# The one-hots of a rank group in a graph kernel's edge sort: four tensor_scalars, or one tensor_tensor

## The chip, the cores and the metric

The kernel runs on one core of a Trainium2 chip. The metric is the device time of one execution in microseconds (us). Three timed runs of the kernel before took 6225.29, 6235.85 and 6241.93 us; their median, 6235.85 us, stands for it below.

## The reference, cut to what matters

A graph of 12500 nodes (128 features each) and 200000 edges goes through two stages, each added to the node features and layer-normalised:

```python
msg = h[src] @ W_msg.T + b_msg + edge_embed[type]        # per edge
messages = segment_sum(msg, dst, 12500)                  # sum over a node's edges
x = layernorm(x + gru_cell(messages, x))
# then three graph layers, of the form
agg = segment_sum(f(h[edge_index[1]], edge_attr), edge_index[0], 12500)
h = relu(batchnorm(agg @ w1 + b1)) @ w2 + b2
x = layernorm(x + h)
```

The edges arrive sorted by `dst`. The sums of the three layers go over `src`, so the kernel first sorts the edges by their `src` (by blocks of 128 nodes, 98 blocks in all), on the chip. The change lies in that sort alone.

## The kernel before, in words

Three stages follow one another: the sort (`sort_vector`, `sort_tensor`, `sort_scalar`, `sort_sync` and the first loop of `quick_gpsimd`), the first network stage (`first_*`), and three graph layers (`layer_*`). Each engine runs its own list of instructions in order, and the order is written out by hand in Python loops; semaphores tie the lists together. No planner moves anything.

The edges lie as 1563 tiles of 128 edges, an edge to a partition. The sort walks through 25 windows of 64 tiles. The tiles of a window (with some at its borders that are ranked twice) are handled in groups of `GT` = 4 tiles, 451 groups in all: 18 in window 0, 20 in each of windows 1 to 14, 16 in each of windows 15 to 23, 9 in the last. For a group the kernel finds each edge's rank, that is how many edges of the same block came before it:

- VectorE makes four one-hots (`rank_onehot`, line 1976): for each tile, 98 fp16 values per partition that say which block the edge belongs to. It compares a row of 98 block numbers (`IOTM`, shifted by -200) with the tile's key (`KEY`, one fp32 number per edge). The keys of a window are written once, by `window_keys`. The row of numbers is laid out as 7 rows of 14.
- TensorE multiplies them (`ranks_tensor`): with a triangle of ones (line 2703, 392 columns), with ones to add earlier tiles of the group to later ones (line 2705, 294, 196 and 98 columns), and with the carry of the group before (line 2709, 392 columns). The result, 4 x 98 counts in PSUM, is `r`.
- VectorE copies the last tile's counts as the next group's carry (line 2052), multiplies the counts by the one-hots into `PRD` (line 2053), makes the one-hots of the group two further on, and sums `PRD` over the 98 blocks (line 2065). The one-hot buffer `OH` exists three times, the PSUM bank and `PRD` twice.
- When a window is ranked, `window_places` turns ranks into row addresses (its last line is 1968), and GpSimd writes each tile's 128 records of 80 bytes to DRAM with an indirect DMA (line 3017), a tile at a time. Before each four tiles of a window it waits until the ranks of the next window have come as far (`ranked_beside`, a wait for line 2053), and for the landing of earlier writes.

From window 4 on, 375 units of other work are laid between the rank groups, 18 to a window (`UNIT_AT`): for up to four cells each, VectorE makes two kinds of one-hots (lines 2028 and 2034), TensorE multiplies them (lines 2725, 2733, 2750), ScalarE copies the results (lines 2457, 2461), and SyncE issues a transposing DMA and stores. They stand in the same in-order lists of VectorE and TensorE as the rank groups.

`BIG` in the rows is one large SBUF buffer, out of which `OH`, `KEY`, `PRD`, `RECA` and most small tiles of the sort are cut.

Of the kernel before, what the change touches and what calls it, by code (L numbers as in the profile page):

```python
# [7 lines left out]
F16 = mybir.dt.float16  # L8
# [7 lines left out]
P = 128  # L16
N = 12500
NB = 98
# [9 lines left out]
GT = 4  # L28
# [534 lines left out]
def general(nc, ctx, kept, used, gathers, x, dst, src, typ, ea, wmsgT, wihT, whhT, emb, bmsg, bih, bhh, encT, w1a, w1b, w2, pv, out):  # L563
# [61 lines left out]
    dw = carve(DR[:, 4060:])  # L625
    OH = [dw(248).bitcast(BF16)[:, 0:W5 * NBIN].rearrange("p (c b) -> p c b", b=NBIN) for _ in range(4)]
    PRD = [dw(W5 * NBIN).rearrange("p (c b) -> p c b", b=NBIN) for _ in range(2)]
# [117 lines left out]
    def sort_vector(v, S, st):  # L745
# [68 lines left out]
        for q in range(NG5):  # L814
# [3 lines left out]
            v.wait_ge(S.hot.sem, S.hot.base + W5 * (q + 1))  # L818
            v.tensor_tensor(PRD[q % 2], R, OH[q % 4], ALU.mult).then_inc(S.prod.sem, 1)
            if q + 2 < NG5:  # L820
# [738 lines left out]
def program(nc, x, dst, src, typ, ea, wmsgT, wihT, whhT, emb, bmsg, bih, bhh, encT, w1a, w1b, w2, pv, out):  # L1559
    ctx = ExitStack()  # L1560
    with ctx:
        def sb(name, shape, dt=F32, into=ctx):
            return into.enter_context(nc.sbuf_tensor(name, shape, dt))
# [35 lines left out]
        IOTA = sb("IOTA", [P, P])  # L1599
# [22 lines left out]
        front = ExitStack()  # L1622
# [22 lines left out]
        RZ = MTB[:, 2, 0:1024].bitcast(F32).rearrange("p (a b) -> p a b", a=2)  # L1645
        DD = MTB[:, 2, 1024:2048].bitcast(F32).rearrange("p (a b) -> p a b", a=2)
        XPS = sb("XPS", [P, 3, 4, 3, P], BF16, front)
        IOTM = sb("IOTM", [P, 7, NB // 7 + 2], F16, front)
        I258 = sb("I258", [P, 3, 88], F16, front)
        BRR = Y[0:1, 0, :, :].rearrange("p a b -> p (a b)")  # L1650
        front.close()
# [16 lines left out]
        big = carve(BIG2)  # L1668
# [4 lines left out]
        POSF = big(CP)  # L1673
        POSI = big(C).bitcast(I32)
        MK = [big(80) for _ in range(2)]
        KEY = [big(80) for _ in range(2)]
        RNK = [big(80) for _ in range(2)]
        TW = [big(80) for _ in range(3)]
        RI = [big(80).bitcast(I32) for _ in range(3)]
        OH = [big(GT * NB // 2).bitcast(F16).rearrange("p (c b) -> p c b", b=NB) for _ in range(3)]  # L1680
        PRD = [big(GT * NB).rearrange("p (c b) -> p c b", b=NB) for _ in range(2)]
        EAR = [big(64 * 16).rearrange("p (c w) -> p c w", w=16) for _ in range(2)]
        RECA = [big(64 * RW).rearrange("p (c w) -> p c w", w=RW) for _ in range(3)]
# [9 lines left out]
        MST = [mst0[:, 512 * i:512 * (i + 1)].bitcast(BF16).rearrange("p (k c) -> p k c", c=P) for i in range(4)]  # L1693
        CAR = big(NB).bitcast(F16).rearrange("p (a b) -> p a b", a=2)
        SELH = big(64).bitcast(F16)
        I132 = big(69).bitcast(F16).rearrange("p (a b) -> p a b", a=3)
        TRIH = big(64).bitcast(F16)
        ONEH = big(64).bitcast(F16)
        TMPI = recs0[:, 0:C].bitcast(I32)
# [54 lines left out]
        hot = sem("rank_onehots")  # L1754
        rank = sem("ranks")
        prod = sem("rank_products")
# [97 lines left out]
        def setup_vector(v):  # L1854
            def own(instr):
                instr.then_inc(*dve.inc())

            v.memset(NULA, 0.0).then_inc(*consts.inc())
            v.wait_ge(consts.sem, 1)
            v.memset(NULA[:, :, 1:2], -1.0).then_inc(*consts.inc())  # L1860
            v.memset(NULA[:, :, 0:1].bitcast(I32), 512 * J).then_inc(*consts.inc())
            own(v.memset(PADX[:], 0.0))
            v.memset(ONE[:], 1.0).then_inc(*consts.inc())
            v.memset(EP[:], EPS).then_inc(*consts.inc())
            v.memset(ZER[:], 0.0).then_inc(*consts.inc())
            v.memset(ONEH, 1.0).then_inc(*consts.inc())
            v.wait_ge(iotas.sem, 7)
            v.tensor_scalar(TRIH, DIF[:], 0.0, None, ALU.is_ge).then_inc(*consts.inc())
            v.tensor_scalar(IDN[:], DIF[:], 0.0, None, ALU.is_equal).then_inc(*consts.inc())
            v.tensor_scalar(SELH, DIF[:, P - 1:P].broadcast_to([P, P]), 0.0, None, ALU.is_equal).then_inc(*consts.inc())  # L1870
            own(v.tensor_scalar(IOTM[:, :, 0:NB // 7], IOTA[:, 0:NB].rearrange("p (a b) -> p a b", a=7), -200.0, None, ALU.add))
            own(v.tensor_copy(IOTH[:], IOTA[:]))
            own(v.memset(B16[:, C:CP], float(NB)))
            own(v.memset(DJ[:, C:CP], 0.0))
            v.wait_ge(idx_head.sem, 32)
            block, sb, rel = (TMPI[:, HEAD * i:HEAD * (i + 1)] for i in range(3))
            own(v.tensor_scalar(block, SRCi[:, 0:HEAD], 7, None, ALU.logical_shift_right))
            own(v.tensor_scalar(sb, DSTi[:, 0:HEAD], 9, None, ALU.logical_shift_right))
            own(v.tensor_scalar(rel, SRCi[:, 0:HEAD], 127, None, ALU.bitwise_and))
            v.wait_ge(dve.sem, dve.total)  # L1880
            own(v.tensor_copy(B16[:, 0:HEAD], block))
            own(v.tensor_copy(DJ[:, 0:HEAD], sb))
            v.tensor_copy(RELS[:, 0:HEAD], rel).then_inc(*consts.inc())
            v.tensor_scalar(V17[:, 0:1], DIF[0:17, 0:1], 0.0, None, ALU.is_equal).then_inc(*consts.inc())
            v.tensor_scalar(V17[:, 1:2], DIF[0:17, 0:1], -16.0, None, ALU.is_equal).then_inc(*consts.inc())
            v.wait_ge(consts.sem, CONST_ALL)
            own(v.tensor_tensor(V17[:, 2:3], V17[:, 0:1], V17[:, 1:2], ALU.add))
# [37 lines left out]
        def window_keys(v, w):  # L1925
            mk, key, sl = MK[w.q % 2][:, 0:w.n], KEY[w.q % 2][:, 0:w.n], slice(w.lo, w.hi)
            if w.dense:
# [42 lines left out]
        def rank_onehot(v, w, i):  # L1970
            g = w.g0 + i
            if g >= 3:
                v.wait_ge(rank.sem, g - 2)
            for c in range(GT):
                at = GT * i + c
                got = v.tensor_scalar(OH[g % 3][:, c, :], IOTM[:, :, 0:NB // 7], KEY[w.q % 2][:, at:at + 1], None, ALU.is_equal)  # L1976
            got.then_inc(*hot.inc())

        def cell_attrs_rest(v, b):
            mine = RECS[b.half % 2][:, 0:b.js, b.at:b.at + b.w, 2:19]  # L1980
# [56 lines left out]
        def sort_vector(v):  # L2037
            window_keys(v, WIN[0])
            rank_onehot(v, WIN[0], 0)
            rank_onehot(v, WIN[0], 1)  # L2040
            for w in WIN:
                for i in range(w.groups):
                    g = w.g0 + i
                    if i == 2 and w.q < 24:
                        window_keys(v, WIN[w.q + 1])
                    if g - 1 in XAT:
                        x_rest(v, XAT[g - 1])
                    if g - 2 in XAT:
                        x_low(v, XAT[g - 2])
                    v.wait_ge(rank.sem, g + 1)  # L2050
                    if CARRY[g][0]:
                        v.tensor_copy(CAR[:, g % 2, :], PS[g % 2][:, (GT - 1) * NB:GT * NB]).then_inc(*car.inc())  # L2052
                    v.tensor_tensor(PRD[g % 2], PS[g % 2][:, 0:GT * NB].rearrange("p (c b) -> p c b", b=NB),
                                    OH[g % 3][:, :, :], ALU.mult).then_inc(*prod.inc())
                    if i + 2 < w.groups:
                        rank_onehot(v, w, i + 2)
                    elif w.q < 24:
                        rank_onehot(v, WIN[w.q + 1], i + 2 - w.groups)
                    if w.q == 0 and 1 <= i < 7:
                        keys_vector(v, i - 1)  # L2060
                    for m in UNIT_AT[g]:
                        for ahead in units_ahead(m):
                            cells_vector(v, ahead)
                    v.wait_ge(prod.sem, g + 1)
                    v.tensor_reduce(RNK[w.q % 2][:, GT * i:GT * i + GT], PRD[g % 2], X, ALU.add).then_inc(*dve.inc())
                    for x in PIECES:
                        if x.w is w and x.b == GT * (i + 1):
                            window_places(v, x)
                if w.q == 1:
                    order_vector(v)  # L2070
            for m in UNIT_REST:
                for ahead in units_ahead(m):
                    cells_vector(v, ahead)
            for m in range(len(UNITS), len(UNITS) + 4):
                for y, u, pair, n in sums_after(m):
                    cell_attr_sums(v, y, u, pair, n)
# [618 lines left out]
        def ranks_tensor(t, w, i):  # L2695
            g = w.g0 + i
            r = PS[g % 2][:, 0:GT * NB].rearrange("p (c b) -> p c b", b=NB)
            oh = OH[g % 3]
            t.wait_ge(hot.sem, g + 1)
            if g >= 2:  # L2700
                t.wait_ge(prod.sem, g - 1)
            fresh = i == 0 and w.fresh
            t.matmul(r, TRIH, oh[:, :, :], start=True, stop=False, skip_group_check=True)
            for c in range(GT - 1):
                got = t.matmul(r[:, c + 1:GT, :], ONEH, oh[:, c, :].unsqueeze(1).broadcast_to([P, GT - 1 - c, NB]),
                               start=False, stop=fresh and c == GT - 2, skip_group_check=True)
            if not fresh:
                t.wait_ge(car.sem, CARRY[g - 1][1])
                got = t.matmul(r, SELH, CAR[:, (g - 1) % 2, :].unsqueeze(1).broadcast_to([P, GT, NB]),  # L2709
                               start=False, stop=True, skip_group_check=True)  # L2710
            got.then_inc(*rank.inc())
# [748 lines left out]
```

## Time and profile before

| what | value |
|---|---|
| timed runs | 6225.29, 6235.85, 6241.93 us |
| profiled execution, span (first to last instruction) | 6981.5 us |
| VectorE busy | 3769.9 us (54%) |
| TensorE busy | 5386.3 us (77%) |
| ScalarE busy | 3302.5 us (47%) |
| GpSimd busy | 4213.9 us (60%) |
| mean granted TensorE clock | 0.859 of full speed |

The page gives no time of the profiled execution beside its span; 6981.5 us is its own time as far as it is known, 745.6 us over the median of the timed runs. Busy time is the union of an engine's instructions; a wait is put down to what ended last before it. "Remote" is a wait for which the trace has no releaser among the core's instructions, "issue" one in which the engine waited for nothing that the profile shows.

### The profile page before, as it was taken

The numbers are of one execution on the slowest core, as the hardware profiler recorded it, in microseconds if no ns is written. First come the engines' busy times: TensorE is split into PE (matmuls) and PEld (weight loads), VectorE is DVE, ScalarE is ACT, GpSimd is POOL, SyncE is SP. The second block draws the span as 40 slices with busy tenths as digits, with TensorE's granted clock in tenths as the row PEclk, the third lists the DMA queues.
The fourth block names the chain that finished last, engine by engine and source line by source line (L and its number), as shares of the span: only waits on it lengthen the run. The fifth ranks groups of instructions, "written<-read, shape, count | busy, mean of one in ns | idle before, by whom it ended". The sixth has DMA issues, their size and how long they took to land.

```text
span 6981.5 us, 88118 instructions
## 1 busy us (share of the span) xinstructions
PE 5386.3 (77%) x26429; PEld 3361.9 (48%) x26429; DVE 3769.9 (54%) x14165; ACT 3302.5 (47%) x4432; POOL 4213.9 (60%) x4243
## 2 busy tenths in 40 slices
PE   4376767676766764666676999999898998898998
PEld 1133333333333322333344666666666666666666
DVE  8576767777766754455566444443333333444443
ACT  1164545555655641122122666665555554554554
POOL 5655555555555556666631666666676666666665
PEclk5588988888988985677776999999999999999999
DMA  7165556556655652333323666667666667666665
GB/s 250 48 144 129 140 121 138 127 134 136 157 127 127 148 138 76 98 101 102 100 78 121 188 190 185 194 196 220 184 186 179 190 191 217 184 184 174 177 185 148
DMA packets 1068177, 1066.40 MB, mean 153 GB/s; under 512 B 494051, under 2 KB 784501, under 8 KB 1067701
## 3 DMA queue, kind: packets, MB, share of 16 engines
q1 hardware_dynamic: 889573, 782.05, 40.1%
q0 software_dynamic: 178128, 278.65, 16.0%
q8 instruction: 220, 3.60, 0.2%
q14 instruction: 256, 2.10, 0.1%
HBM read 747.21 MB, written 216.68 MB: 138 GB/s over the span
## 4 chain that ended last, share of the span: by engine, by line
PE 44%; another core or an unknown queue 6%; DVE 4%; issue 4%; ACT 2%; DMA 1%; SPq 0%; DVEq 0%; ACTq 0%
PE ps L2965 27%; PE ps L2935 4%; PE ps L2848 2%; PE ps L2899 2%; PE ps L2809 2%; PE ps L2810 1%; DVE BIG L2197 1%; PE ps L2909 1%; PE ps L2910 1%; PE ps L2811 1%; ACT MSR L2575 1%; DVE MSR L2258 0%; PE ps L2812 0%; PE ps L2914 0%
## 5 line engine op out<-in xcount | busy, mean ns | idle before, releaser
L3051 POOL DMA_INDIRECT GL<-h_gathered,IDXA x2058 | 2112.6, 1027 | 1227.7 <-issue 568.5
L2965 PE MATMUL ps<-MSR,HP 128*128 128x512 f32 (+1 forms) x9000 | 2375.0, 410 | 174.9 <-ACT MSR L2575 71.2
L3017 POOL DMA_INDIRECT rec_q<-BIG x1563 | 1513.7, 968 | 1156.2 <-issue 473.6
L2575 ACT CAST MSR<-MS 128x1024 fp32r<-128x1024 uint8 (+1 forms) x1500 | 1491.8, 1028 | 1272.9 <-PE ps L2965 820.3
L2965 PEld LDWEIGHTS ps<-MSR,HP 128*128 128x128 f32 x9000 | 1675.6, 195 | 624.9 <-issue 168.5
L2750 PE MATMUL ps<-MTB,XPS 128*128 128x512 bf16 x4410 | 1312.2, 416 | 1.1 <-DMA XPS<-x_parts 0.8
L2258 DVE CAST MSR<-MS 128x1024 fp32r<-128x1024 uint8 (+1 forms) x750 | 522.6, 699 | 1236.7 <-PE ps L2965 738.5
L2457 ACT CAST MT<-ps 128x512 uint16<-128x512 f32 x735 | 427.4, 582 | 959.2 <-remote 633.3
L2461 ACT CAST MTB<-MT 128x1024 bf16<-128x1024 uint8 x735 | 767.9, 1045 | 64.8 <-PE ps L2750 10.3
L3033 POOL DMA_INDIRECT BIG<-x_parts,SRCq x611 | 582.8, 954 | 341.5 <-issue 164.4
L2750 PEld LDWEIGHTS ps<-MTB,XPS 128*128 128x128 bf16 x4410 | 439.7, 103 | 248.7 <-issue 68.1
L2935 PE MATMUL ps<-GL,SL 128*128 128x384 bf16 (+1 forms) x2058 | 456.0, 338 | 8.9 <-issue 7.3
L2709 PE MATMUL ps<-BIG 128*128 128x392 f16 x435 | 165.2, 380 | 354.4 <-DVE BIG L2052 269.1
L2733 PE MATMUL ps<-BIG 128*128 128x256 bf16 x738 | 215.5, 293 | 286.8 <-DVE BIG L2034 83.7
L2034 DVE TENSOR_SCALAR BIG<-I,BIG 128x258 bf16<-128x258 f16 x982 | 335.0, 399 | 188.3 <-remote 162.5
L2197 DVE TENSOR_SCALAR BIG<-IO,DREL 128x256 bf16<-128x256 f16 x1579 | 352.7, 299 | 94.2 <-remote 84.6
L2239 DVE TENSOR_SCALAR SL<-IOTH,RELA 128x128 bf16<-128x128 f16 x2058 | 387.1, 263 | 0.0
L1976 DVE TENSOR_SCALAR BIG<-IOTM,BIG 128x98 f16<-128x98 f16 x1804 | 346.5, 254 | 0.0
L2809 PE MATMUL ps<-WE,BIG 10*128 10x512 f32 x196 | 166.3, 940 | 197.7 <-ACT XMT L2522 158.8
L2052 DVE CAST BIG<-ps 128x98 f16<-128x98 f32 x435 | 109.6, 252 | 306.9 <-remote 288.0
L2733 PEld LDWEIGHTS ps<-BIG 128*128 128x128 bf16 x738 | 77.6, 105 | 395.7 <-issue 179.7
L2935 PEld LDWEIGHTS ps<-GL,SL 128*128 128x128 bf16 x2058 | 154.7, 98 | 229.3 <-issue 166.2
(248 smaller groups left out, 6244.4 us busy)
## 6 DMA issues: line engine op xcount, KB each, us to landing
MS<-counts SPq DMA_DIRECT2D x1080, 256.0 KB
counts<-BIG SPq DMA_DIRECT2D x360, 256.0 KB
XPS<-x_parts SPq DMA_DIRECT2D x192, 384.0 KB
GL<-h_gathered,IDXA POOLq DMA_INDIRECT x2058
rec_q<-BIG POOLq DMA_INDIRECT x1563
rec_q<-BIG SPq DMA_DIRECT2D x44, 490.0 KB, 10.4
HTI<-h_cols SPq DMA_DIRECT2D x72, 256.0 KB
h_dense<-PCL SPq DMA_DIRECT2D x30, 512.0 KB
```

The lines of the kernel that those rows point to most:

```text
L2197: got = v.tensor_scalar(hot[:, i, :], IO256[:, :], DREL[:, GT * q + i:GT * q + i + 1], None, ALU.is_equal)
L2239: got = v.tensor_scalar(SL[:, r % LR, i, :], IOTH[:, :], RELA[:, q + i:q + i + 1], None, ALU.is_equal)
L2258: v.tensor_copy(MSR[:, g % RM, :, 0:w].rearrange("p t (c s) -> p t c s", s=P), MSB[:, i % MR, 0:4 * w].rearrange("p (c h s t) -> p h t c s ...
L2457: s.copy(MT[:, m % 3, 512 * i:512 * (i + 1)].bitcast(U16), PS[PAIR[(p0 + i) % 2]][:, :]).then_inc(*mt_out.inc())
L2461: s.copy(MTB[:, m % 3, 1024 * i:1024 * (i + 1)], MT[:, m % 3, 512 * i:512 * (i + 1)].bitcast(U8)).then_inc(*mtb.inc())
L2575: s.copy(MSR[:, g % RM, :, 0:w].rearrange("p t (c s) -> p t c s", s=P), MSB[:, i % MR, 0:4 * w].rearrange("p (c h s t) -> p h t c s", h=2, ...
L2750: got = t.matmul(PS[6 + x.j % 2][:, :], XPS[:, x.load % 3, i, part, :], MTB[:, m % 3, 512 * i:512 * (i + 1)], start=4 * x.u + i + part == ...
L2935: got = t.matmul(bank[:, 0:w], SL[:, r % LR, i, :], GL[:, r % LR, i, 0:w], start=at + i == 0, stop=at == 1 and i == TS[1] - 1, skip_group_ ...
L2965: got = t.matmul(bank[:, 0:w], HP[:, d, part, :], MSR[:, g % RM, d % 2, 0:w], start=d + part == 0, stop=lay > 0 and d + part == BD, skip_g ...
L3017: g.indirect_dma_start(out=RAd, out_offset=bass.IndirectOffsetOnAxis(ap=POSI[:, c:c + 1], axis=0), in_=RECA[q % 3][:, c - a, :], in_offset ...
L3033: g.indirect_dma_start(out=XG[:, r % QR, i, 0:3 * P], out_offset=None, in_=XPd, in_offset=bass.IndirectOffsetOnAxis(ap=SRCi[:, GT * q + i: ...
L3051: g.indirect_dma_start(out=GL[:, r % LR, i, 0:3 * P], out_offset=None, in_=HGd[lay], in_offset=bass.IndirectOffsetOnAxis(ap=IDXA[:, a + i: ...
```

## The change

The four instructions of line 1976 become one. It reads a constant `BINS` in which each of the 98 shifted block numbers stands four times, and the four keys of the group repeated for each block; its output, and so `OH`, now has the tile as its innermost index (98 x 4 in place of 4 x 98). The keys are stored as fp16 in place of fp32. `BINS` takes 196 words of `BIG`; `IOTM` goes, and `I132`, a constant of the units, moves out of `BIG` into its place. The readers of `OH`, the product in line 2053 and the matmuls of `ranks_tensor`, read it through a rearranged view, in which neighbouring elements lie four fp16 (8 bytes) apart.

```diff
-        IOTM = sb("IOTM", [P, 7, NB // 7 + 2], F16, front)
+        I132 = sb("I132", [P, 3, 46], F16, front)
...
-        KEY = [big(80) for _ in range(2)]
+        KEY = [big(40).bitcast(F16) for _ in range(2)]
...
-        OH = [big(GT * NB // 2).bitcast(F16).rearrange("p (c b) -> p c b", b=NB) for _ in range(3)]
+        OH = [big(GT * NB // 2).bitcast(F16).rearrange("p (b c) -> p b c", c=GT) for _ in range(3)]
...
-        I132 = big(69).bitcast(F16).rearrange("p (a b) -> p a b", a=3)
+        BINS = big(GT * NB // 2).bitcast(F16).rearrange("p (b c) -> p b c", c=GT)
...
-            own(v.tensor_scalar(IOTM[:, :, 0:NB // 7], IOTA[:, 0:NB].rearrange("p (a b) -> p a b", a=7), -200.0, None, ALU.add))
+            own(v.tensor_scalar(BINS[:, :, :], IOTA[:, 0:NB].unsqueeze(2).broadcast_to([P, NB, GT]), -200.0, None, ALU.add))
...
-            for c in range(GT):
-                at = GT * i + c
-                got = v.tensor_scalar(OH[g % 3][:, c, :], IOTM[:, :, 0:NB // 7], KEY[w.q % 2][:, at:at + 1], None, ALU.is_equal)
-            got.then_inc(*hot.inc())
+            keys = KEY[w.q % 2][:, GT * i:GT * i + GT].unsqueeze(1).broadcast_to([P, NB, GT])
+            v.tensor_tensor(OH[g % 3][:, :, :], BINS[:, :, :], keys, ALU.is_equal).then_inc(*hot.inc())
...
                     v.tensor_tensor(PRD[g % 2], PS[g % 2][:, 0:GT * NB].rearrange("p (c b) -> p c b", b=NB),
-                                    OH[g % 3][:, :, :], ALU.mult).then_inc(*prod.inc())
+                                    OH[g % 3].rearrange("p b c -> p c b"), ALU.mult).then_inc(*prod.inc())
...
-            oh = OH[g % 3]
+            oh = OH[g % 3].rearrange("p b c -> p c b")
```

## Rows read from the trace of the kernel before

**Rows 1.** Span and mean granted TensorE clock of the core.
```profile
core 0: 6981.5 us, clock 0.859
```

**Rows 2.** Busy time by engine in windows 4 to 24 of the sort (columns named).
```profile
core 0: us, PE busy (x) PEld busy (x) DVE busy (x) ACT busy (x) POOL busy (x), PEclk, DMA share, GB/s
...
303.00:2620.00 2317.00, 1606.15 (x9161) 822.97 (x9161) 1648.37 (x6341) 1244.70 (x1638) 1292.92 (x1342) 0.85 0.59 135
```

**Rows 3.** GpSimd's scatter, whole sort: durations, then its waits (us, times).
```profile
L3017 POOL DMA_INDIRECT rec_q<-BIG x1563: 952/958/1733, 22.7 to 2674.4; - x196
...
  issue: 473.6, 1350
  DMA rec_q<-BIG: 260.7, 139
  DVE BIG L2053: 212.6, 58
  DVE BIG L1968: 209.3, 16
```

**Rows 4.** Waits of VectorE put down to "remote": us, times, longest (17 rows).
```profile
DVE BIG L2052 <- remote: 288.0, 73, 12.1
...
DVE BIG L2034 <- remote: 162.5, 43, 13.1
DVE WE L2034 <- remote: 102.1, 29, 13.3
...
DVE PC L1994 <- remote: 59.0, 6, 16.9
...
DVE BIG L2053 <- remote: 1.0, 1, 1.0
```

**Rows 5.** One such wait in order of time: start us, us, instruction, idle before.
```profile
226.09 0.51 PE L2709 MATMUL ps<-BIG 128*128 128x392 f16 x1 [8.34 <-issue]
...
236.97 0.26 DVE L2052 CAST BIG<-ps 128x98 f16<-128x98 f32 x1 [9.30 <-remote]
```

**Rows 6.** VectorE's work of one rank group, in order of time.
```profile
1204.54 0.56 DVE L2053 TENSOR_TENSOR BIG<-ps,BIG 128x392 f32<-128x392 f32 x1
1205.01 0.77 DVE L1976 TENSOR_SCALAR BIG<-IOTM,BIG 128x98 f16<-128x98 f16 x4
1205.70 0.55 DVE L2065 TENSOR_REDUCE BIG<-BIG 128x4 f32<-128x392 f32 x1
```

**Rows 7.** VectorE by line and shape, 0 to 2620 us: busy us, mean ns.
```profile
L1976 DVE TENSOR_SCALAR BIG<-IOTM,BIG 128x98 f16<-128x98 f16 x1804 | 346.5, 254 | 0.0
L2028 DVE TENSOR_SCALAR BIG<-BIG 128x132 bf16<-128x132 f16 x1104 | 233.5, 274 | 0.5
...
L1918 DVE TENSOR_TENSOR RT<-Y,PC 128x512 f32<-128x512 f32 x24 | 16.4, 683 | 15.9 <-ACT PC L2477 13.9 <-issue 2.0
...
L1954 DVE TENSOR_SCALAR BIG<-BIG 128x80 int32<-128x80 int32 x13 | 2.6, 204 | 0.5
L2018 DVE TENSOR_SCALAR BIG<-BIG 128x104 int32<-128x104 int32 x7 | 1.8, 257 | 0.0
...
L1954 DVE TENSOR_SCALAR BIG<-BIG 128x64 int32<-128x64 int32 x9 | 1.8, 197 | 0.3
L2018 DVE TENSOR_SCALAR BIG<-BIG 128x92 int32<-128x92 int32 x7 | 1.7, 244 | 0.0
```

**Rows 8.** The same in the layers, for a cast that reads every second byte.
```profile
L2258 DVE CAST MSR<-MS 128x1024 fp32r<-128x1024 uint8 x720 | 509.6, 710 | 1193.0 <-PE ps L2965 702.8 <-issue 281.2 <-remote 161.8
```

**Rows 9.** TensorE by line and shape, 303 to 2620 us.
```profile
L2705 PE MATMUL ps<-BIG 128*128 128x294 f16 x371 | 111.1, 299 | 0.0
...
L2705 PE MATMUL ps<-BIG 128*128 128x98 f16 x371 | 79.0, 213 | 0.0
```

**Rows 10.** VectorE, then GpSimd, at the same moment, in order of time.
```profile
1212.36 0.86 DVE L1982 TENSOR_TENSOR BIG<-BIG 128x680 f32<-128x680 f32 x1
...
1212.56 1.49 POOL L3017 DMA_INDIRECT rec_q<-BIG  x1 [0.30 <-issue]
```

## The prediction, before the result was known

> **What bounds the kernel now.** I read the span first [rows 1]: 6981.5 us, with nothing known around it, against a median of 6235.85. All durations below come from that profiled execution, which is 745.6 us longer than the runs that count, so a gain read from it must be brought down to them.
>
> The change touches the sort alone. It ends with the last scatter of GpSimd, which runs from 22.7 to 2675.4 us [rows 3]; nothing of the next stage starts before. So I read GpSimd's own account of these 2652.7 us: 1563 writes of 968 ns mean make 1513 us, and its waits are 473.6 (issue, 0.30 us between two writes), 260.7 for landings of its own writes, 212.6 for line 2053 (the ranks of the next window have not come far enough) and 209.3 for line 1968 (the window's places are not ready; 17.3 of it lies ahead of the first write). The reader is to see that some 405 us of the sort are waits for VectorE's rank loop, and that without them a window of 64 tiles would cost GpSimd 64 x (968 + 303) ns = 81 us, and 92 with its share of the landings.
>
> VectorE is 71% busy in windows 4 to 24, TensorE 69% [rows 2]. VectorE's idle time there is mostly "remote" [rows 4]. One of them in order of time [rows 5]: line 2709, whose result line 2052 needs, is over at 226.6 us, and line 2052 starts at 236.97, in a stretch where nothing in the program stands between them. Such waits, which no instruction ends, sum to 1139.0 us on VectorE (17 rows, of which the sort's four large ones make 611.6). I take them to be what makes the profiled execution longer. If the 745.6 us divide as these waits do, 611.6/1139.0 of it, 400 us, belong to the sort, and in a timed run it lasts about 2275 us. Of the 400 I give the 2317 us of windows 4 to 24 [rows 2] their share of the sort's time, 2317/2653, so 350, which leaves 1967 us for the 1342 instructions of GpSimd there, nearly all of them writes (21 windows of 64 tiles), 94 us to a window. That is the point of the case: VectorE's rank loop with the units takes about 94 us a window in a timed run, and GpSimd's own floor is 81 to 92. The two run almost abreast.
>
> **The change part by part.**
>
> *Removed:* 1804 tensor_scalars. In a group, from the first one's start to the next instruction's start is 1205.70 - 1205.01 = 0.69 us [rows 6].
>
> *Added:* 451 tensor_tensors of 392 fp16 elements with both inputs in SBUF. The trace has none of this kind. Upper end: one element a cycle, as in line 1918, 683 ns for 512 [rows 7]. Line 2053 with 392 takes 0.56 and its successor starts 0.47 after it [rows 6], so about 0.09 of a duration overlaps. The fixed part of line 1918 is 683 - 512/0.96 = 150 ns; 150 + 408 = 558, less 0.09 = 0.47 us. Lower end: two elements a cycle, which the fp16 one-hots do now (98 to 132 elements cost 20 ns, 0.59 ns an element [rows 7]); 150 + 204 = 354, less 0.09 = 0.27 us. All operands are two bytes wide and run with step 1 innermost, like the present one-hots, so I take 0.27. Gain for VectorE: 0.42 us a group, 189 us in 451 groups (0.22 and 99 at the upper end).
>
> *Moved to another layout:* three readers of `OH` now step 8 bytes between elements. Line 2053 reads it on VectorE. Upper end: line 2018 steps 80 bytes and pays (257 - 244)/12 = 1.08 ns an element, where line 1954, with neighbours, pays (204 - 197)/16 = 0.44 [rows 7]: at least half the rate. At half the rate line 2053 grows by 392 x 1.04 = 0.41 us a group, which eats the gain. Lower end: nothing, as in line 2258, which reads every second byte and takes 710 ns for 1024 elements [rows 8], two a cycle. Eight bytes is nearer to two than to eighty; I take nothing.
>
> The Trainium skill has two rules here that do not agree. "Vector Engine (DVE) Microarchitecture Reference", section 5.2 Measured stream behaviour on trn2, wants runs of two adjacent 4-byte words for the full rate and gives about 0.65 cycle an element otherwise: by it line 2053 would pay 0.27 us (estimate from that page) and the gain shrink to 0.15. "Advanced Engine Details and Errata", section "Memory Cachelines", wants two hits on a 16-byte line, which a step of 8 bytes gives: by it line 2053 pays nothing. No row here has an 8-byte step, so neither is settled.
>
> TensorE reads the same layout in lines 2703 and 2705: 392 + 588 = 980 columns a group, at (299 - 213)/196 = 0.44 ns a column [rows 9]. Lower end nothing; upper end, half the rate, 0.43 us more a group. Line 2709 reads `CAR`, which is unchanged. I take nothing, for the same reason.
>
> *Small parts.* `BINS` is filled once with 392 elements, at most 0.4 us more at the start, and four one-hots of the first piece give that back. `KEY` as fp16: 25 writes, same elements; nothing either way within 1 us. `I132` moves, with the same elements and steps: nothing.
>
> *GpSimd beside the new instruction.* A write of line 3017 takes 958 ns in the median, 1.49 us where a two-input tensor_tensor of 0.86 us ran beside it [rows 10]. Its mean is 968, so all such stretches together cost 10 ns x 1563 = 16 us, for some 146 long instructions of this kind (lines 1918, 1923, 1982, 1986), 0.11 us each at most. The new ones are 0.35 long and 451: between nothing and 0.11 x 0.35/0.8 x 451 = 22 us. I take 5.
>
> The Trainium skill ("VectorE: DVE Perf Modes", section "Two Vector instructions with no wait between them") says that the second of two SBUF inputs comes through a read interface shared with GpSimd. The old one-hots have one tensor input. By that rule this item is a cost and the sign agrees with rows 10.
>
> *What of it is on the path.* In windows 0 to 2 GpSimd is behind the ranks anyway. In windows 3 to 24 (393 groups) VectorE gets 393 x 0.42 = 165 us shorter, 8.4 us for a window of 20 groups, 6.7 for one of 16. In the profiled execution it could all come out of the 405 us of waits. In a timed run 94 us a window can fall only to what is late next, which is GpSimd at 81 to 92; the landings it waits for overlap its waits for VectorE in part, so I put it at 91.5. That is 2.5 us a window, 21 windows: 52 us, less the 5 above, plus 1 at the start: about 47. Forecast: 6236 - 47 = 6189 us. For the profiled execution of the changed kernel, with its longer waits, I expect the sort to end some 100 us earlier.
>
> **The rivals.**
>
> *GpSimd is the bound in timed runs.* If a somewhat larger part of the 745.6 us lay in the sort, VectorE's loop is under GpSimd's 92 us and the gain is hidden. For it: in the profile GpSimd is 56% busy and waits only 0.3 us before most writes; against it: the 405 us of waits for VectorE. Time: 6236 and up to 10 more or less.
>
> *All of it comes through.* If the remote waits are also in the timed runs, VectorE sets every window: 165 less, 6071 us. For it: rows 3 as they stand. Against it: 745.6 us must then have gone elsewhere.
>
> *The new instruction runs one element a cycle,* so the change does little of what it says: 0.22 us a group, 4.4 a window, of which the 2.5 above is partly reached: 20 to 30 us, 6211.
>
> *Slower: the stepped reads run at half the rate.* VectorE then gains 0.42 and loses 0.41; TensorE pays 0.43 us a group, 8.6 us a window of 20. Its rank matmuls stand in one queue with the units', and VectorE waits for both, so about half is exposed as soon as this loop is the later one, which at 94 against 92 it is from the first microsecond: 4.3 x 21 = 90 us, 6326 us. For it: line 2018's rate. Against it: line 2258's. The Trainium skill ("Vector Engine (DVE) Microarchitecture Reference", section 5.2 Measured stream behaviour on trn2) speaks for its VectorE part; "Advanced Engine Details and Errata", section "Memory Cachelines", speaks against.
>
> **How the numbers follow.** Forecast 38%, own range 6150 to 6222; GpSimd the bound 25%; one element a cycle 10%; all comes through 10%; stepped reads slower 17%. A difference under 0.3% (19 us) can't be told from none here. Faster: 0.90 of the 38, 0.6 of the 10, and the 10: 0.50. Slower: the 17 and 2 of the second case: 0.19. Same: 0.31. The range leaves out 8% below (most of "all comes through") and 12% above (two thirds of "stepped reads"): 6095 to 6300 us.
>
> **What would show it.** In the trace after: the one-hot at 0.35 us (0.56 would be one element a cycle); line 2053 at 0.56 (0.83 or 0.97 would be the stepped read); line 2705 at 0.44 ns a column; GpSimd's waits for lines 2053 and 1968 at 250 to 350 us in place of 422; its mean at 968 to 980 ns. The forecast is wrong if those waits fall and the timed runs do not, or if line 2053 or the rank matmuls grow.

## The result, and the profile after

The changed kernel takes 6240.97 us (median of 20 runs, 6222.64 to 6258.45), the kernel before 6229.6 (20 runs, 6206.81 to 6241.97). The ratio is 1.0021 (95% interval 1.0012 to 1.0031): 11 to 13 us slower, where 47 us faster was forecast. The loss is smaller than the 0.3% below which the prediction spoke of no change, but the interval leaves out 1.

The profiled execution of before, on which the sum was made, was not like the others. A second profile of the same kernel (`e0`, below) spans 6246.9 us in place of 6981.5 [rows 1], and in neither it nor the profile after does any VectorE wait stand under "remote" [rows 4]. So rows of after are set beside `e0` as well.

The span and clock of after:

```profile
core 0: 6238.2 us, clock 0.890
```

and of `e0`:

```profile
core 0: 6246.9 us, clock 0.911
```

The mean granted TensorE clock does not make the difference: of 30 timed runs of the kernel before (beside `d0`, below), the 5 with a mean clock under 0.9 take 6246.7 us in the mean, the other 25 6244.0.

VectorE in after, by line and shape up to 2410 us (busy us, mean ns; then idle before):

```profile
L2051 DVE TENSOR_TENSOR BIG<-ps,BIG 128x392 f32<-128x392 f32 x451 | 250.7, 556 | 7.3 <-PE ps L2707 7.3
L2063 DVE TENSOR_REDUCE BIG<-BIG 128x4 f32<-128x392 f32 x451 | 248.8, 552 | 0.1
...
L1975 DVE TENSOR_TENSOR BIG<-BIG 128x392 f16<-128x392 f16 x451 | 159.1, 353 | 0.0
```

Line 1975 is the new one-hot: 353 ns, the prediction's lower end, against 4 x 254 for the old ones [rows 7]. Line 2051 is the product that now reads `OH` in steps of 8 bytes: 556 ns, as before the change [rows 6].

TensorE in after, 303 to 2400 us, same columns:

```profile
L2701 PE MATMUL ps<-BIG 128*128 128x392 f16 x370 | 189.3, 512 | 0.6 <-DVE BIG L1975 0.6
L2703 PE MATMUL ps<-BIG 128*128 128x294 f16 x370 | 163.6, 442 | 0.0
...
L2707 PE MATMUL ps<-BIG 128*128 128x392 f16 x359 | 125.3, 349 | 16.6 <-DVE BIG L2050 16.5
L2703 PE MATMUL ps<-BIG 128*128 128x98 f16 x370 | 100.5, 272 | 0.0
```

Lines 2701 and 2703 read the stepped layout: (442 - 272)/196 = 0.87 ns a column, against 0.44 [rows 9]. Line 2707 has 392 columns as well, reads neighbours, and takes 349. Here TensorE reads an 8-byte step at half the rate; line 2051 on VectorE does not notice it.

GpSimd's scatter in after (durations, then what ended its waits, us and times):

```profile
L3015 POOL DMA_INDIRECT rec_q<-BIG x1563: 952/958/2116, 20.9 to 2400.9; - x196
...
  issue: 442.5, 1311
  DMA rec_q<-BIG: 408.2, 226
  DVE BIG L1968: 15.4, 1
  DVE BIG L2051: 7.6, 25
```

The same view of `e0`, the kernel before:

```profile
L3017 POOL DMA_INDIRECT rec_q<-BIG x1563: 952/958/1728, 22.8 to 2417.0; - x196
...
  issue: 439.3, 1303
  DMA rec_q<-BIG: 436.5, 227
  DVE BIG L1968: 17.3, 1
  DVE BIG L2053: 9.8, 32
```

This is the reading that decides. In an ordinary execution of *before* GpSimd already waits next to nothing for VectorE: 27.1 us, 17.3 of them ahead of the first write, in place of the 421.9 of [rows 3]. Its landing waits, for the landing of its own earlier writes, are 436.5 in place of 260.7. VectorE was never late, so 0.42 us less a group had nothing to shorten. The sort's end differs from one profile of the same kernel to the next by some 25 us (2401.9 here, 2427.4 in a second profile of the changed kernel), so these ends do not show the loss; the means of the writes do, below.

### The profile page after: what moved, and what is told of

Same layout as the page of the kernel before. It is cut to its first block, busy times and chain, and to the rows that moved or that the text cites. A ratio compares the mean times of both kernels' runs of the same rounds, so it can differ in the third digit from the quotient of the medians.

```text
span 6238.2 us, 86584 instructions
## 1 busy us (share of the span) xinstructions
PE 5225.0 (84%) x26248; PEld 3302.8 (53%) x26429; DVE 3588.9 (58%) x12812; ACT 3328.9 (53%) x4432; POOL 4238.9 (68%) x4243
## 4 chain that ended last, share of the span: by engine, by line
PE 47%; POOL 6%; issue 3%; DMA 2%; DVE 2%; ACT 1%; SPq 1%; DVEq 0%; POOLq 0%; ACTq 0%
PE ps L2963 30%; PE ps L2933 5%; POOL BIG L3031 4%; PE ps L2897 2%; PE ps L2807 2%; PE ps L2846 1%; POOL GL L3049 1%; PE ps L2808 1%; PE ps L2907 1%; PE ps L2908 1%; DMA MS<-counts 1%; DMA h_dense<-PCL 1%; DVE BIG L2195 1%; PE ps L2809 1%; PE ps L2912 0%
## 5 line engine op out<-in xcount | busy, mean ns | idle before, releaser
L2963 PE MATMUL ps<-MSR,HP 128*128 128x512 f32 (+1 forms) x9000 | 2287.3, 402 | 61.7 <-ACT MSR L2573 38.4
L2573 ACT CAST MSR<-MS 128x1024 fp32r<-128x1024 uint8 (+1 forms) x1500 | 1508.8, 1029 | 961.7 <-PE ps L2963 871.0
L2963 PEld LDWEIGHTS ps<-MSR,HP 128*128 128x128 f32 x9000 | 1640.4, 189 | 454.1 <-issue 61.2
L2748 PE MATMUL ps<-MTB,XPS 128*128 128x512 bf16 x4229 | 1160.0, 387 | 11.9 <-issue 1.3
L2703 PE MATMUL ps<-BIG 128*128 128x294 f16 (+2 forms) x1353 | 320.3, 356 | 0.0
L2846 PE MATMUL ps<-BIG 128*128 128x393 bf16 x1203 | 244.5, 358 | 74.4 <-DMA BIG<-x_parts,SRCq 74.4
L2723 PE MATMUL ps<-BIG 128*128 128x51 bf16 x1104 | 209.5, 190 | 114.6 <-DVE BIG L2026 110.2
L2430 ACT COPY BIG<-BIG 128x1024 f32<-128x1024 f32 (+2 forms) x25 | 27.2, 1088 | 449.4 <-DMA rec_q<-BIG 441.1
L2703 PEld LDWEIGHTS ps<-BIG 128*128 128x128 f16 x1353 | 151.8, 112 | 211.6 <-issue 104.4
```

The lines of the kernel that those rows point to most:

```text
L2573: s.copy(MSR[:, g % RM, :, 0:w].rearrange("p t (c s) -> p t c s", s=P), MSB[:, i % MR, 0:4 * w].rearrange("p (c h s t) -> p h t c s", h=2, ...
L2748: got = t.matmul(PS[6 + x.j % 2][:, :], XPS[:, x.load % 3, i, part, :], MTB[:, m % 3, 512 * i:512 * (i + 1)], start=4 * x.u + i + part == ...
L2963: got = t.matmul(bank[:, 0:w], HP[:, d, part, :], MSR[:, g % RM, d % 2, 0:w], start=d + part == 0, stop=lay > 0 and d + part == BD, skip_g ...
```

## The experiments

Theory A: the sort is set by GpSimd, and the loss comes of the new one-hot's second SBUF input, which stretches GpSimd's writes. Theory B: TensorE's stepped reads cost it. Theory C: VectorE's pace is what matters, a faster one being worse. Theory D: the tiles that the change moves cost it. Ratios are against runs of the kernel before on the same chip, with 95% intervals; "write mean" is the mean of the 1563 writes in the one profile. The edits below are shortened: `...` stands for what is cut within a line, and waits, semaphore counts and the tiles' declarations are left out.

| run | what differs | ratio (interval) | write mean, ns |
|---|---|---|---|
| e0 | before, again | one run, 6249.16 us (before 6237.92) | 966 |
| e1 | new op, tile outermost | 1.0048 (1.0034 to 1.0062) | 988 |
| e2 | old ops into the new layout | 0.9993 (0.9982 to 1.0003) | 968 |
| e3 | before + 0.42 us, two SBUF inputs | 0.9996 (0.9986 to 1.0005) | 974 |
| e4 | before + 2 old one-hots | 0.9991 (0.9981 to 1.0000) | 968 |
| e5 | before, fewer one-hots of line 2028 | other path, see below | 968 |
| e6 | changed + 2 short one-input one-hots | 1.0013 (1.0002 to 1.0025) | 972 |
| e7 | e1 with keys in PSUM | 1.0018 (1.0009 to 1.0027) | 966 |
| d0 | changed, again | 1.0017 (1.0003 to 1.0030) | 974 |
| d1 | changed, old places | 1.0018 (1.0006 to 1.0031) | 974 |
| d2 | before, new places | 0.9994 (0.9982 to 1.0006) | 968 |
| d3 | e1, old places | 1.0035 (1.0019 to 1.0052) | 992 |
| e10 | before + 0.56 us, two SBUF inputs | 1.0006 (0.9993 to 1.0018) | 989 |
| e11 | before + 0.56 us, SBUF and PSUM | 0.9975 (0.9963 to 0.9987) | 972 |
| e8 | before, late landing wait | 0.9437 (0.9425 to 0.9450) | 971 |
| e9 | changed, late landing wait | 0.9459 (0.9447 to 0.9471) | 980 |
| f1 | e7, late landing wait | 0.9431 (0.9412 to 0.9450) | 975 |
| f2 | e11, late landing wait | 0.9620 (0.9600 to 0.9640) | 975 |

### Is VectorE the bound? (e0, e2, e4, e5)

e0 is the kernel before, unchanged, for a second profile (read above):

> The kernel before, unchanged, for a second profile. Theory A (the new one-hot's second SBUF input stretches GpSimd's scatter writes, and the scatter sets the sort's end): without the long remote waits the sort ends near 2390 us as in the changed kernel (2401.9), GpSimd waits under 40 us for VectorE, landings near 400, and a write takes 968 ns on average against 974. Theory B (the stepped read makes the rank matmuls half as fast and part of that comes through): the write takes 974 here too, and the sort's end differs by TensorE's waits. Theory C (VectorE ahead of the scatter moves other transfers onto the landings): landing waits here some 13 us lower than the 408 of the changed kernel.

e2 lets the four old one-hots write the new layout, so that the readers step and no operation with two inputs is added:

```diff
-  v.tensor_scalar(OH[g % 3][:, c, :], IOTM[...], KEY[...], None, ALU.is_equal)
+  v.tensor_scalar(OH[g % 3][:, :, c], IOTM[...], KEY[...], None, ALU.is_equal)   # OH and its readers as in the change
```

> Four tensor_scalars as before, written into the new layout, so TensorE and the product read in steps of 8 bytes, and no two-input one-hot. Theory A: as before within 6 us, write mean 968 ns. Theory B: slower by about 13 us, the rank matmuls at 0.87 ns a column. Theory C: as before.

0.9993. Its stepped matmuls take 512 and 442 ns as in after, and its one-hots 425 ns in place of 254, written in steps. Neither costs time: Theory B falls, and so does the rival of the stepped reads.

e4 makes VectorE slower in every group:

```diff
+  for c in range(2):
+      extra = v.tensor_scalar(SCR[:, NB * c:NB * (c + 1)], IOTM[...], KEY[w.q % 2][:, at:at + 1], None, ALU.is_equal)
   for c in range(GT):      # the four one-hots as before
```

> The kernel before with two more one-hots per rank group (98 fp16 each, one SBUF tensor input, written to a scratch tile that nothing reads): VectorE is about 0.34 us a group longer, GpSimd's interface to SBUF is not touched by a second input. Theory A (the second SBUF input of the new one-hot stretches GpSimd's writes): ratio 1.000 within 0.001, write mean 966 to 968 ns. Theory C (a faster VectorE is what costs the time, since work that it hands on earlier meets the scatter): a slower VectorE should then gain or be free, 0.998 to 1.000. If VectorE were the bound, 0.34 x 451 = 153 us more, 1.025.

0.9991: two one-hots more in each of 451 groups, 0.17 us each from start to start, make 154 us more work for VectorE, and they cost nothing. e5 makes VectorE faster in another place, where no operation is added:

```diff
-  for i in range(x.n):
+  for i in range(x.n if m < 8 else 1):      # around line 2028
```

> The kernel before, in which VectorE leaves out all but the first of the up to four one-hots of line 2028 from unit 8 on (the sums of the units are then of old one-hots): VectorE gains about what the change gave it, some 0.4 us a rank group in windows 4 to 24, and no operation with a second SBUF input is added. Theory A: 1.000 within 0.001, write mean 966 to 968 ns. Theory C: slower as the change was, 1.001 to 1.003, with ScalarE and VectorE further ahead. If VectorE were the bound: 0.975.

Its whole time, 19857.53 us, says nothing: with other sums the program went on another way behind the sort. Its sort is read from the trace: from the first write's start to the last one's end 2390.0 us, against 2395.2 in `e0`, 2389.4 in e2 and 2384.0 in e4. Within the noise of one profile VectorE's pace, slower by 0.34 us a group (e4) or faster by some 0.45 (e5: 204 us less busy time in line 2028), leaves the sort as it is: VectorE is not the bound. Theory C was not timed by it, and e4's ratio lay within the expectations of both Theory A and Theory C.

### Is it the second SBUF input? (e1, e3, e6, e7)

e1 has the new operation with the tile as outermost index, so that the key's innermost step is 0 and the readers see neighbours (the edit is against the changed kernel):

```diff
-  keys = KEY[...][:, GT * i:GT * i + GT].unsqueeze(1).broadcast_to([P, NB, GT])
+  keys = KEY[...][:, GT * i:GT * i + GT].unsqueeze(2).broadcast_to([P, GT, NB])   # BINS, OH, readers: 4 x 98
```

> One tensor_tensor as in the change, but with the tile as the outer index, so OH is as before and no reader steps; the key's innermost step is 0, so I expect 0.56 us for it in place of 0.35. Theory A: the port is held twice as long per group, slower than before by 13 to 25 us, write mean 974 to 984 ns. Theory B: no difference from before (within 6 us), write mean 968. Theory C: between, 0 to 10 us slower.

1.0048. The operation takes 558 ns in place of 353, the prediction's upper end. VectorE is still faster than before, by about 0.2 us a group, and the loss is more than twice that of the change. The write mean is 988 ns; (988 - 966) ns x 1563 = 34 us, of about 30 lost.

e3 adds an operation with two SBUF inputs to the kernel before:

```diff
+  v.tensor_tensor(SCR[...], IOTA[...], DIF[...], ALU.mult)      # 2 x 128 fp32 elements, 416 ns
```

> The kernel before with one more tensor_tensor per group, 256 fp32 elements from two SBUF constants into a scratch tile nobody reads (0.42 us, 0.27 of it streaming). Theory A: slower by 10 to 20 us, write mean 974 to 980 ns. Theory B: as before within 6 us (VectorE is not the bound). Theory C: as before or slightly faster, since VectorE gets slower.

A miss for Theory A: the writes stretch as in after (974 ns), the time does not grow (0.9996).

e6 brings the changed kernel back to the old pace with two more one-input one-hots (112 elements each):

> The changed kernel with two more single-input one-hots per group (112 fp16 each, to a scratch tile): VectorE is back at about the pace of before, the one-hot with two SBUF inputs stays. Theory A: the loss stays, 1.001 to 1.003, write mean 974. Theory C: the loss goes, 1.000 within 0.001.

1.0013. The write mean is 972 ns, which puts (972 - 966) ns x 1563 = 9 us on the sort, 0.15%. With the pace of before back, about as much is lost as the writes account for. That speaks for Theory A and against Theory C, which expected 1.000, though narrowly: the interval begins at 1.0002.

e7 is e1 with the keys copied to PSUM once a window, so that the operation (552 ns) has one SBUF input (the edit is against e1):

```diff
-  keys = KEY[w.q % 2][:, GT * i:GT * i + GT].unsqueeze(2)...
+  keys = PS[g % 2][:, at:at + GT].unsqueeze(2)...
```

> The one tensor_tensor with the tile as outermost index (558 ns, 1.0048 in an earlier run), but its keys are read from PSUM instead of SBUF (copied there once a window, in two parts), so that it has one SBUF input and the same length. Theory A: the loss goes, 0.999 to 1.001, write mean 966 to 970 ns in place of 988. If the loss came of VectorE's pace or of where the tiles lie (Theories C and D): 1.004 to 1.006, write mean still some 985.

The write mean falls from 988 to 966 ns, as Theory A wants, and the loss from 0.48 to 0.18%; but it does not vanish.

### Is it the moved tiles? (d0 to d3)

d1 and d3 put the tiles of the changed kernel and of e1 back where the kernel before has them; d2 gives the kernel before the places of the change. The edit of d1:

```diff
-  I132 = sb("I132", ...)                       # changed kernel
+  ROWS = sb("ROWS", [P, GT * NB + 258], ...)   # d1: BINS and I258 in one small tile, I132 back in BIG
-  KEY = [big(40).bitcast(F16) for _ in range(2)]
+  KEY = [big(80)[:, 0:40].bitcast(F16) for _ in range(2)]
```

> The changed kernel once more, as the yardstick for the runs beside it: every theory expects 1.001 to 1.003.

> The changed kernel with its SBUF tiles where the kernel before has them (KEY keeps its 80 words and uses half, I132 back in BIG, BINS in the small tile beside I258). All instructions are those of the change. Theory A (the second SBUF input stretches GpSimd's writes): 1.001 to 1.003, as without the move, write mean 974 ns. Theory D (the moved tiles cost the time): 0.999 to 1.0005.

> The kernel before with its SBUF tiles where the changed kernel has them (80 words fewer ahead of RNK, I132 out of BIG, the keys in the room of BINS). All instructions are those of before. Theory A: 0.999 to 1.0005, write mean 966 to 968 ns. Theory D: 1.001 to 1.003.

> The one tensor_tensor with the tile as outermost index (558 ns, 1.0048 in an earlier run) with the tiles where the kernel before has them. Theory A: 1.004 to 1.006, write mean 988 ns. Theory D in full: 0.999 to 1.001. A share of each: 1.002 to 1.004.

1.0017, 1.0018, 0.9994, 1.0035. The loss stays with the instructions and does not follow the tiles: Theory D falls. d0 gives the result once more.

### A pair that differs in the second input alone (e10, e11)

```diff
   v.tensor_tensor(PRD[g % 2], PS[g % 2]..., OH[g % 3]..., ALU.mult)
+  v.tensor_tensor(PRD[(g + 1) % 2], IOTA..., DIF..., ALU.mult)          # e10: SBUF, SBUF
+  v.tensor_tensor(PRD[(g + 1) % 2], IOTA..., PS[g % 2]..., ALU.mult)    # e11: SBUF, PSUM
```

> The kernel before with one more tensor_tensor per rank group, 392 fp32 elements (about 0.56 us), both inputs in SBUF, its result overwritten unread. Theory A (the second SBUF input stretches GpSimd's writes, and that alone sets the time): write mean 984 to 990 ns, 1.003 to 1.005. If a stretched write is made up for by shorter landing waits, as the extra operation of 416 ns hinted: 0.999 to 1.001 with the same write mean.

> The same extra operation with its second input in PSUM: same length, one SBUF input. Theory A: write mean 966 to 968 ns, 0.999 to 1.0005. If a long VectorE operation of any kind costs the time, as the keys in PSUM hinted: 1.001 to 1.003.

The extra operation, then the scatter, in e10 (by line: busy us, mean ns; idle before, by what ended it):

```profile
L2059 DVE TENSOR_TENSOR BIG<-IOTA,DIF 128x392 f32<-128x392 f32 x451 | 251.0, 556 | 0.0
...
L3024 POOL DMA_INDIRECT rec_q<-BIG x1563 | 1545.8, 989 | 875.0 <-issue 441.8 <-DMA rec_q<-BIG 405.2 <-DVE BIG L1968 19.2
```

and in e11:

```profile
L2059 DVE TENSOR_TENSOR BIG<-IOTA,ps 128x392 f32<-128x392 f32 x451 | 249.3, 553 | 0.0
...
L3024 POOL DMA_INDIRECT rec_q<-BIG x1563 | 1518.8, 972 | 863.5 <-issue 438.2 <-DMA rec_q<-BIG 397.3 <-DVE BIG L1968 20.1
```

Same operation, same length, 27 us more of writes where the second input is in SBUF; the medians of the timed runs differ by 6253.1 - 6237.55 = 15.6 us, and the intervals do not overlap. The second input's place costs time. But neither ratio is where Theory A put it: both lie lower, by up to some 0.4%, and e11 is faster than the kernel before, with the least landing waits of all runs with the early wait (397.3 us; leaving out the first profile of before, where other waits covered them). Its write mean of 972 ns is above the 966 to 968 that was expected; a part of that is that the undisturbed write is longer in this trace (median 961 ns in place of 958).

### Take the landing waits away (e8, e9, f1, f2)

GpSimd waits for the landing of the four writes before; here it asks two writes later:

```diff
-  if quad and (c - a) % GT == 1:
+  if quad and (c - a) % GT == 3:
       g.wait_ge(scat[q % 3][(quad - 1) % 2].sem, scattered_to(q, quad - 1))
```

> The kernel before with GpSimd's wait for the landing of the four writes before moved two writes later in each four. In the runs so far some 230 such waits of 2.0 us in the mean make 470 us of the sort; two more writes in between cover about 2.5 us. If the landings bound the sort: faster, down to 0.95 (300 us), until VectorE or the writes themselves bound it. If a landing only takes longer when more writes are on their way: 1.000.

> The same on the changed kernel. If the landings hid VectorE's gain, it shows here: the ratio lies below that of the kernel before with the late wait, by up to 0.02. If GpSimd's own writes are the bound then too: the changed one lies above it by some 0.001 to 0.002.

The scatter's row in e8:

```profile
L3017 POOL DMA_INDIRECT rec_q<-BIG x1563 | 1517.5, 971 | 548.6 <-issue 449.0 <-DMA rec_q<-BIG 66.9 <-DVE BIG L1968 25.1
```

in e9:

```profile
L3015 POOL DMA_INDIRECT rec_q<-BIG x1563 | 1531.0, 980 | 546.8 <-issue 446.0 <-DMA rec_q<-BIG 70.1 <-DVE BIG L1968 19.6
```

The landing waits fall from 436.5 to 66.9 us, and the kernel from 6252.71 to 5905.55: the landings were the second half of the bound. With most of them gone the change's loss stands alone: the writes are 1531.0 - 1517.5 = 13.5 us longer, the scatter from first to last write 2062.4 - 2048.8 = 13.6, and the timed medians 5916.12 - 5905.55 = 10.6 (the five runs of e8 all lie below the five of e9). VectorE's gain does not show here either.

f1 and f2 repeat e7 and e11 with the late wait:

> The late landing wait together with the one tensor_tensor whose keys lie in PSUM (one SBUF input). With the landing waits nearly gone the sort should be GpSimd's writes and their 0.30 us gaps. Theory A: 0.943 to 0.945, as the kernel before with the late wait (0.9437), write mean some 967 to 971 ns; what the keys in PSUM lost without the late wait (1.0018) then lay in the landing waits. If keys in PSUM cost time in another way: 0.946 or more.

> The late landing wait together with the extra operation of 0.56 us whose second input is in PSUM, which without it gained 0.25%. If that gain lay in shorter landing waits: gone, 0.943 to 0.946. If a slower VectorE gains in another way, it stays: 0.941 or less. If VectorE becomes the bound once the landings are gone (451 x 0.47 = 212 us more work): above 0.95.

f1: 0.9431, no slower than e8. What e7 lost is gone with the landing waits, which suggests that it lay there (its write mean, 975, is above what was expected; the median is 962, as in e8). f2: 0.9620, its row:

```profile
L3024 POOL DMA_INDIRECT rec_q<-BIG x1563 | 1524.1, 975 | 650.3 <-issue 451.6 <-DVE BIG L1968 145.7 <-DMA rec_q<-BIG 40.9
```

Here at last GpSimd waits for VectorE, 145.7 us for the windows' places: that is the row to look for when VectorE is the bound. So f2 does not tell where e11's gain came from.

**The better version.** The late landing wait on the kernel before, 5905.55 us, 0.9437 (0.9425 to 0.9450), beats both kernels; f1 (0.9431) can't be told from it.

## Why the prediction was wrong

**The step that failed** is the division "94 us to a window" for VectorE against "81 to 92" for GpSimd, and with it the 2.5 us a window that were to come through. Both halves were off.

GpSimd's floor was 98, not 91.5: `e0` takes 2395.2 us from first to last write, 98.1 for 64 tiles. The landing waits were taken from a trace in which VectorE's stalls had covered part of them: 260.7 us were seen, 436.5 stand in `e0`. The prediction said that landings overlap the waits for VectorE "in part", and for that took 0.5 us a window off the floor. It works the other way: without the stalls the covered part comes out, (436.5 - 260.7) us in 24.4 windows, 7.2 a window more.

VectorE's loop was not 94 but at most about 80. f2, where it is the bound at least in part, takes 2155.3 us, 88.3 a window, with 0.47 us a group added (from the extra operation's start to the next one's), 8.7 a window: an estimate of 80 for the loop of before, an upper one, as GpSimd still sets part of f2. e8 bears it out: 2048.8 us, 84 a window, with next to no wait for VectorE. So the change took 8 us from a loop that had some 18 to spare.

Behind the 94 stands one step. The "remote" waits were rightly seen not to belong to a timed run, but of the 745.6 us by which the profile was longer, 400 were given to the sort by a ratio of sums, and all that was left of the sort's time was read as VectorE's pace. In `e0` every one of the sort's 611.6 us of "remote" waits is gone, and yet the sort is only some 257 us shorter (2395.2 in place of 2652.7), because GpSimd's landing waits came out beneath them. What was left was GpSimd's time, not VectorE's. Then two numbers 2% apart were compared.

**Rivals.** "GpSimd is the bound in timed runs" (25%) is what happened: its 6236 and up to 10 more is near the measured loss of 11 to 13. "All of it comes through" falls with `e0`, "one element a cycle" with 353 ns, "stepped reads" with e2.

**By the other steps.** The new operation: 0.35 us, as forecast. Line 2051: nothing, as taken. The start: the first write begins at 20.9 us, in `e0` at 22.8, where 1 us was taken. TensorE's stepped read: taken at nothing, in fact the upper end, 0.43 us a group (980 columns at 0.87 in place of 0.44 ns); hidden all the same, since TensorE is not on the path (e2). Of the two rules of the Trainium skill that did not agree, "Advanced Engine Details and Errata", section "Memory Cachelines" (two hits on a line of 16 bytes suffice), has line 2051's 556 ns for it and TensorE's 0.87 ns a column against it; the 0.65 cycle of "Vector Engine (DVE) Microarchitecture Reference", section 5.2 Measured stream behaviour on trn2, does not show in line 2051.

GpSimd beside the new operation: taken at 5 us from a bound of 22, measured 6 to 8 ns a write (974 against 966 and 968), 10 to 13 us. Since it falls on the engine that sets the sort's end, and no gain stands against it, this small term is as large as the whole result. e8 beside e9 shows it without most of the landing waits; with the early wait it is less clean, since e3 and e10 have stretched writes and no loss. The prediction's own test, that it fails if the waits for VectorE fall and the timed runs do not, has come out, though these waits had fallen without the change.

**How a write is stretched** can be seen in after's trace, in order of time:

```profile
1206.10 0.96 POOL L3015 DMA_INDIRECT rec_q<-BIG  x1 [0.30 <-issue]
...
1206.57 0.35 DVE L1975 TENSOR_TENSOR BIG<-BIG 128x392 f16<-128x392 f16 x1
...
1263.41 1.20 POOL L3015 DMA_INDIRECT rec_q<-BIG  x1 [0.30 <-issue]
...
1263.43 0.35 DVE L1975 TENSOR_TENSOR BIG<-BIG 128x392 f16<-128x392 f16 x1
```

The first write has the new one-hot in its middle and takes the usual 0.96 us; the second starts together with it and takes 1.20. Over the whole sort, 51 pairs in which the one-hot starts from 0.15 us ahead of the write to 0.05 after have writes of 1100 ns in the mean, and 167 in which it starts 0.05 to 0.65 after, 958. In e10 the first kind takes 1217 ns (58 pairs), in e11, with the input in PSUM, 960 (53 pairs). So it is mostly a collision at the write's start, and how much it costs depends on how the two engines fall against each other. The Trainium skill's "VectorE: DVE Perf Modes", section "Two Vector instructions with no wait between them", has the second SBUF input come through an interface shared with GpSimd; e10 beside e11 agrees.

**What stays open.** Why an extra VectorE operation seems to shorten landing waits. The runs with a slower VectorE, e2, e3, e4 and e11, lie at 0.9993, 0.9996, 0.9991 and 0.9975, all below 1, e11 clearly so; it may be why e3 and e10 lost nothing with stretched writes. So a share of Theory C, that VectorE's pace moves the landings, is not excluded where the wait is early. Open too is why e7 lost 0.18% with unstretched writes: f1 points to the landing waits, but e7's own trace has 437.3 us of them, against 436.5 in `e0`, and what moves them was not shown.

## What to carry to other kernels

An engine's waits in one trace are not its floor: where two things are awaited, only the later one is booked, and the other comes out when the first is gone (here 260.7 us of landing waits became 436.5). Before a gain on VectorE is counted, slow VectorE by the same amount in an experiment: if nothing happens, the gain is worth nothing. Merging one-input operations into one with two SBUF inputs can cost the GpSimd beside it, also where VectorE itself gets faster.

## What was not expected of the hardware

- A step of 8 bytes in fp16 halves the rate at which TensorE reads its moving operand (0.87 against 0.44 ns a column) and is free for VectorE's tensor_tensor with one input in PSUM and the stepped one in SBUF (556 against 557 ns).
- A tensor_tensor in fp16 with repeated keys takes 353 ns for 392 elements where the four keys are innermost, 558 where the key's innermost step is 0: twice the time an element, if the fixed part is the prediction's 150 ns.
- GpSimd's indirect write takes 0.14 us longer on average (1100 against 958 ns) where the two-input fp16 operation meets its start, and nothing where it falls in its middle.
- Waiting for landed writes two writes later takes 370 us of 436.5 from GpSimd's waits and 5.6% from the kernel's time.
